# A graph-attention layer and a mixture-of-experts layer in one kernel: five changes in the order of issue

## The chip, the cores and the metric

The kernel runs on one NeuronCore of one Trainium2 chip. The metric is the device time of one execution in microseconds (us). A core has five engines with an instruction stream each: TensorE (PE in the profile, with PEld for its weight loads), VectorE (DVE), ScalarE (ACT), GpSimd (POOL) and SyncE (SP). They wait for each other through semaphores; in this kernel every wait and every order of instructions is written by hand. DMAs are issued by SP and ACT (the profile's hardware queues q1 and q10) and by POOL (its software queue q0).

## What is computed

```python
def reference(x, adj, W, a1, a2, Wr, br, W1, b1, W2, b2):
    # x: [1354, 512], adj: [1354, 1354], all weights float32, 8 experts
    xn = layernorm(x)
    h = xn @ W
    e = leaky_relu(h @ a1 + (h @ a2).T, 0.2)
    attention = softmax(where(adj > 0, e, -9e15), axis=1)
    x = x + relu(attention @ h)
    xn = layernorm(x)
    probs = softmax(xn @ Wr + br)
    gate, idx = max(probs), argmax(probs)          # top-1 routing
    pos = cumsum(one_hot(idx), axis=0)             # tokens past 168 of an expert are dropped
    expert_in[e, pos] = gate * xn
    out_e = relu(expert_in[e] @ W1[e] + b1[e]) @ W2[e] + b2[e]
    return x + gate * out_e[pos]
```

## The kernel before

The 1354 rows are 11 tiles of 128 (the last has 74). The kernel has three stages.

**Start and h.** `normal` (ACT, L456) normalizes a tile of x, `x_turn` (PE, L1161) transposes it into PSUM by four transposes, `x_high` (ACT, L465 and L469) copies it out, and for the first two tiles `h_raw` (PE, L1174) multiplies it in float32 with the first or second half of the weights, four matmuls each. Later tiles use `h_product` (PE, L1192), in which every operand is split into a high and a low part (`w_high`, ACT L492, and `w_low`, DVE L743). `spread_a` (PE, L1144) broadcasts the vector a1 or a2 over 128 rows by one matmul, from which `dots` (DVE, L736) forms W·a; the second half of `h_raw` waits for these. `spin` (PE, L1135) runs matmuls whose result nobody reads. In the first microseconds PE's order is: 8 spins, a1, tile 0's transposes, a2, tile 0's first half, tile 1's transposes.

**Attention.** One iteration t of the loop: PE transposes the next tile's probabilities (`p_turn`, L1240) in three groups of columns b = 0, 1, 2, and after each group runs a third of tile t's product (`attend`, L1254); after the third group it transposes the finished tile t-1 (`x2_turn`, L1264), and in between it computes the router's `logits` (L1275) of tile t-2. `logits(t)` waits for `x2_copy(t)` (ACT, L596), which waits for `x2_turn(t)`. For t = 2 `logits(0)` stands after the second third of the product, for later t after the first. ACT runs per iteration, in this order, `relu_out(t-1)` (L558), `x2_copy(t-2)`, `p_high` for group 0 (L569), the exponentials `exps(t+2)` (L589), `p_high` for group 1, `low_slope(t+3)` (L580), `p_high` for group 2 (L571, L572). DVE runs `p_low` for group 2 of tile t (L828, L830), `argument(t+2)` (L810, which `exps(t+2)` waits for), `p_low` for group 0 of tile t+1 (L825, which waits for `p_high` of the same), `sum_inverse` (L817), `penalty(t+3)` (L781), `stats2` (L842), `scores(t+3)` (L788) and `offsets(t+3)` (L796 to L803, which `low_slope(t+3)` waits for).

**Experts.** Tokens are gathered per expert e by an indirect DMA from the rows in DRAM: `gather_x1(e)` (POOL, L412), two DMAs of 84 rows for each expert. `prepare(e)` (DVE, L1088 and L1092) scales them, `in_turn(e)` (PE, L1440) transposes them, `first_layer` and `second_layer` (PE, L1448) multiply with W1[e] and W2[e], `out_turn` (PE, L1478) transposes back, `final` (DVE, L1114) adds, and `scatter_out` (POOL, L419) writes. PE's order for expert e is first layer of e, `in_turn(e+1)`, `out_turn(e-1)`, second layer of e. SP loads W1[e] and W2[e] (L294, L299), 1 MB each, into two buffers; the first such load in this stage, W1[2], waits for the landing of `gather_x1(2)`. POOL gathers experts 1, 2 and 0 in this order, and expert 0 only once expert 1's rows have landed.

## Time and profile before

| | us |
|---|---|
| median of 3 runs | 273.21 |
| lowest, highest | 273.18, 274.08 |
| the profiled execution, its time | 273.21 |
| the profiled execution, its span | 271.4 |
| PE busy | 259.2 (95%) |
| PE weight loads busy | 229.1 (84%) |
| DVE busy | 151.2 (56%) |
| ACT busy | 110.7 (41%) |
| POOL busy | 79.7 (29%) |

The span runs from the first to the last instruction of the profiled execution; 1.8 us of its time lie around it. PE is the engine with the most work. Its busy share says that it always has a matmul in flight, not that it works at its peak. A start at 78.80 in a row means 78.80 us after the span's start.

### The profile page before, as it was taken

The page shows a single profiled execution, that of the slowest core. Times are in us where ns is not written, and L with a number is a line of the kernel's source. Part 1 is how long each engine was busy: PE and PEld are TensorE (multiplying, and loading weights), DVE is VectorE, ACT ScalarE, POOL GpSimd, SP SyncE. Part 2 cuts the span into 40 slices and gives each one's busy share as a digit, 9 for nine tenths or more (in the row PEclk, how much of TensorE's full clock was granted, in tenths as well). Part 3 has the DMA queues.
Part 4 walks back from the last instruction along what each step waited for, and adds up shares of the span by engine and source line. Part 5 has one row for each costly group of instructions (what it writes and reads, how often), then busy time and mean ns, then how long its engine had stood idle before and what let it go on. Part 6 is the DMA issues. An engine that isn't in the chain of part 4 may idle for free.

```text
span 271.4 us, 4635 instructions
## 1 busy us (share of the span) xinstructions
PE 259.2 (95%) x1686; PEld 229.1 (84%) x1686; DVE 151.2 (56%) x386; ACT 110.7 (41%) x228; POOL 79.7 (29%) x107
## 2 busy tenths in 40 slices
PE   7989999999999999999999999989999999999990
PEld 2579999988888888888888877779999999999980
DVE  3947849996878986785752465714122432242131
ACT  2365785864766466357352121122323313213110
POOL 4224780000341332021021033445603152221122
PEclk9999999999999999999999999999999999999996
DMA  6991000221488898311220213115996879773001
GB/s 234 317 295 35 1 4 0 74 78 54 152 216 271 287 261 249 119 69 39 77 80 0 79 41 90 37 40 158 356 335 222 234 230 320 211 228 136 12 7 42
DMA packets 18201, 38.62 MB, mean 142 GB/s; under 512 B 2698, under 2 KB 3018, under 8 KB 18180
## 3 DMA queue, kind: packets, MB, share of 16 engines
q1 hardware_dynamic: 15188, 32.34, 37.1%
q0 software_dynamic: 2176, 4.80, 6.2%
q10 hardware_dynamic: 816, 1.21, 1.3%
q8 instruction: 12, 0.20, 0.3%
q14 instruction: 9, 0.07, 0.1%
HBM read 31.10 MB, written 8.31 MB: 145 GB/s over the span
## 4 chain that ended last, share of the span: by engine, by line
PE 89%; DVE 3%; POOL 3%; ACT 2%; issue 2%; POOLq 0%; DVEq 0%; ACTq 0%
PE bank L1254 31%; PE bank L1448 27%; PE bank L1192 5%; PE bank L1240 5%; PE bank L1174 3%; PE bank L1275 3%; PE bank L1478 2%; PE bank L1264 2%; PE bank L1440 2%; PE bank L1144 1%; PE bank L1135 1%; PE bank L1161 1%; PE bank L1349 1%; PE bank L1220 1%; POOL prob L367 1%
## 5 line engine op out<-in xcount | busy, mean ns | idle before, releaser
L1254 PE MATMUL bank<-h_hi,pt_lo 128*128 128x512 f32 (+3 forms) x121 | 50.4, 417 | 0.0
L1254 PE MATMUL bank<-h_lo,pt_hi 128*128 128x512 f32 (+3 forms) x121 | 47.8, 395 | 0.0
L1254 PE MATMUL bank<-h_hi,pt_hi 128*128 128x512 f32 (+3 forms) x121 | 47.7, 394 | 0.0
L1448 PE MATMUL bank<-adj_s,w 128*128 128x168 f32 x256 | 38.1, 306 | 1.1 <-ACT adj_s L660 0.9
L1448 PE MATMUL bank<-prob,w 128*128 128x168 f32 x256 | 38.3, 306 | 0.4 <-ACT prob L650 0.4
L1448 PEld LDWEIGHTS bank<-adj_s,w 128*128 128x128 f32 x256 | 36.7, 190 | 1.7 <-issue 1.7
L381 POOL TENSOR_TENSOR x_all<-x_all,w_raw 128x512 f32<-128x512 f32 x10 | 17.7, 1771 | 69.4 <-ACT w_raw L558 69.4
L1448 PEld LDWEIGHTS bank<-prob,w 128*128 128x128 f32 x256 | 36.9, 190 | 1.1 <-issue 1.1
L660 ACT ACTIVATE adj_s<-bank,b_cols 128x168 f32<-128x168 f32 x32 | 11.1, 398 | 41.9 <-PE bank L1448 41.9
L1254 PEld LDWEIGHTS bank<-h_hi,pt_hi 128*128 128x128 f32 (+3 forms) x121 | 22.2, 184 | 5.9
L1254 PEld LDWEIGHTS bank<-h_lo,pt_hi 128*128 128x128 f32 (+3 forms) x121 | 22.4, 185 | 4.4
L1254 PEld LDWEIGHTS bank<-h_hi,pt_lo 128*128 128x128 f32 (+3 forms) x121 | 22.3, 184 | 4.5
L1102 DVE TENSOR_SCALAR adj_s<-bank,b_cols 128x168 f32<-128x168 f32 x16 | 5.5, 388 | 31.2 <-PE bank L1448 31.2
L580 ACT ACTIVATE wide<-adj_s,off_b 128x1354 f32<-128x1354 f32 (+1 forms) x11 | 15.8, 1434 | 13.0 <-DVE off_b L803 13.0
L825 DVE TENSOR_TENSOR pt_lo<-bank,pt_hi 128x512 fp32r<-128x512 f32 (+1 forms) x22 | 14.6, 665 | 11.0 <-ACT pt_hi L569 11.0
L419 POOL DMA_INDIRECT out_dram<-x_all,dest x10 | 9.5, 947 | 33.3 <-DVE x_all L1114 31.8
L810 DVE SCALAR_TENSOR_TENSOR adj_s<-adj_s,off_a,wide 128x1354 f32<-128x1354 f32 (+1 forms) x11 | 17.8, 1619 | 0.9 <-ACT wide L580 0.9
L569 ACT ACTIVATE pt_hi<-bank 128x512 fp32r<-128x512 f32 (+1 forms) x22 | 12.6, 581 | 13.9 <-PE bank L1240 13.9
L1240 PE MATMUL bank<-ident,prob 128*128 128x128 f32 (+3 forms) x121 | 17.6, 271 | 0.0
L788 DVE CUSTOM_DVE_ANT_0 adj_s<-adj_s,wide 128x1354 f32<-128x1354 f32 (+1 forms) x11 | 17.1, 1553 | 0.6 <-ACT wide L511 0.5
L589 ACT ACTIVATE prob<-adj_s 128x1354 f32<-128x1354 f32 (+1 forms) x11 | 14.7, 1341 | 5.7 <-DVE adj_s L810 5.6
L1114 DVE SCALAR_TENSOR_TENSOR x_all<-bank,gate_s,x_all 84x512 f32<-84x512 f32 x10 | 7.0, 743 | 17.0 <-PE bank L1478 17.0
(153 smaller groups left out, 430.6 us busy)
## 6 DMA issues: line engine op xcount, KB each, us to landing
w<-in_L_ffn_W_dram SPq DMA_DIRECT2D x16, 1024.0 KB, 6.6
adj_s<-in_adj_dram SPq DMA_DIRECT2D x10, 677.0 KB, 4.9
x_rows<-x_all SPq DMA_DIRECT2D x10, 257.0 KB, 3.6
out_dram<-x_all SPq DMA_DIRECT2D x10, 256.0 KB
x_all<-in_x_dram SPq DMA_DIRECT2D x9, 256.0 KB, 4.9
w_raw<-in_L_gnn_W_dram ACTq DMA_DIRECT2D x4, 256.0 KB, 4.3
adj_s<-in_adj_dram SPq DMA_DIRECT2D x1, 391.4 KB
x_all<-x_rows,src POOLq DMA_INDIRECT x10, 6.6
```

Source lines behind the costliest of these rows:

```text
L381: pool.tensor_tensor(x_all[0:R, t, 0:D], x_all[0:R, t, 0:D], relu_s[0:R, :], ALU.add).then_inc(s_x1, 1)
L569: act.activation(pt_hi[:, par, k0:k1, 0:R], v[:, :, 0:R], ACT.Copy).then_inc(s_phi[b], 1)
L580: act.activation(score2[0:R, :], arg[t % 3][0:R, :], ACT.Identity, scale=SLOPE, bias=off_b[0:R, t % 2, :]).then_inc(s_low, 1)
L589: act.activation(prob[0:R, par, :], arg[t % 3][0:R, :], ACT.Exp, accum_out=rsum[0:R, par, :]).then_inc(s_prob, 1)
L660: ins = act.activation(hid[par][:, c, :], hid_ps[c // 2][:, (c % 2) * CAP:(c % 2 + 1) * CAP], ACT.Relu, bias=b_cols[:, 0, bass.ds(e * KC + ...
L788: dve.tensor_tensor_reduce(arg[t % 3][0:R, :], arg[t % 3][0:R, :], f2b[0:R, :], 1.0, LEAST, ALU.add, ALU.max, fmax[0:R, t % 2, :]).then_in ...
L810: dve.scalar_tensor_tensor(arg[t % 3][0:R, :], arg[t % 3][0:R, :], off_a[0:R, t % 2, :], score2[0:R, :], ALU.add, ALU.max).then_inc(s_arg, 1)
L825: dve.tensor_tensor(pt_lo[:, par, k0:k1, 0:R], v[:, :, 0:R], pt_hi[:, par, k0:k1, 0:R].bitcast(F32), ALU.subtract).then_inc(s_plo[b], 1)
L1192: ins = pe.matmul(h_ps[par][j][0:R, 0:c1 - c0], a[:, par, c, 0:R], w[:, c, c0:c1], start=(n == 0 and c == 0), stop=(n == 2 and c == KC - 1))
L1240: ins = pe.transpose((pt_ps if t else pt0_ps)[b][0:K, o:o + R], prob[0:R, par, k * P:k * P + K], ident[0:R, 0:R])
L1254: ins = pe.matmul(o_ps[par][0:R, :], p[0:K, par, k, 0:R], h[0:K, k, :], start=(k == 0 and n == 0), stop=(k == NT - 1 and n == 2))
L1448: ins = pe.matmul(ps[f // 2][:, (f % 2) * CAP:(f % 2 + 1) * CAP], w[:, c, f * P:(f + 1) * P], v[:, c, :], start=(c == 0), stop=(c == KC - 1))
```

## The change

Five places change; no instruction is added to or taken from the computation, but PE runs 10 spins at the start where it ran 8.

- SP waits for the landing of `gather_x1(1)` where it waited for that of `gather_x1(2)`, ahead of the weight loads of experts 2 to 7.
- POOL issues `gather_x1(2)` behind `gather_x1(0)`, as the first round of the loop that issues the later experts' gathers.
- ACT runs `w_high(1)` ahead of `normal(2)`.
- DVE runs `p_low` for group 0 of tile t+1 ahead of `argument(t+2)`, in each round of the attention loop.
- PE runs 4 spins, both broadcasts, 6 spins and then tile 0's transposes. And `logits(0)` stands after the first third of tile 2's product, as it does for all others.

```diff
--- before.py
+++ after.py
@@ -318,7 +318,7 @@
                 if 1 <= t <= 4:
                     (load_w1, load_w2)[(t - 1) % 2]((t - 1) // 2, (t - 1) // 2)
 
-            sp.wait_ge(s_x1g[2], 32)
+            sp.wait_ge(s_x1g[1], 32)
             sweep(sp, load_expert, 0, 0, E, start=2)
 
             sp.wait_ge(s_end[0], 32 * (E // 2))
@@ -424,12 +424,11 @@
             pool.wait_ge(s_rows[1], 16 * (NT - EARLY))
             pool.wait_ge(s_src, 1)
             gather_x1(1)
-            gather_x1(2)
             pool.wait_ge(s_x1g[1], 32)
             pool.wait_ge(s_xg, 2)
             gather_x1(0)
             pool.wait_ge(s_dest, 1)
-            for e in range(3, E + 2):
+            for e in range(2, E + 2):
                 if e >= 4:
                     scatter_out(e - 4)
                 if e < E:
@@ -514,8 +513,8 @@
             normal(1)
             w_high(0)
             x_high(1)
+            w_high(1)
             normal(2)
-            w_high(1)
             normal(3)
             x_high(2)
             h_high(0)
@@ -1025,9 +1024,9 @@
             for t in range(1, NT - 1):
                 par = t % 2
                 p_low(t, par, 2)
+                p_low(t + 1, 1 - par, 0)
                 if t + 2 < NT:
                     argument(t + 2)
-                p_low(t + 1, 1 - par, 0)
                 sum_inverse(t + 1, 1 - par)
                 if t + 3 < NT:
                     penalty(t + 3)
@@ -1135,14 +1134,15 @@
                     pe.matmul(hid_ps[0][:, :], ones[:, :], ones[:, :].unsqueeze(1).broadcast_to([P, 4, P]),
                               start=True, stop=True)
 
-            spin(8)
+            spin(4)
             pe.wait_ge(s_const, 3)
 
-            def spread_a(i):
-
-                pe.wait_ge(s_a[i], 16)
-                pe.matmul(row_ps[i][:, :], half[0:1, :].broadcast_to([1, P]), a_rows[:, i, :], start=True,
-                          stop=True).then_inc(s_ab, 1)
+            def spread_a():
+
+                for i in range(2):
+                    pe.wait_ge(s_a[i], 16)
+                    pe.matmul(row_ps[i][:, :], half[0:1, :].broadcast_to([1, P]), a_rows[:, i, :], start=True,
+                              stop=True).then_inc(s_ab, 1)
 
             def x_turn(t):
                 R, par = rows(t), t % 2
@@ -1351,9 +1351,9 @@
                 if t == NT - 1 and c1 == KC:
                     ins.then_inc(s_gt, 1)
 
-            spread_a(0)
+            spread_a()
+            spin(6)
             x_turn(0)
-            spread_a(1)
             h_raw(0, 0)
             x_turn(1)
             h_raw(1, 0)
@@ -1401,12 +1401,9 @@
                 par = t % 2
                 p_turn(t + 1, 1 - par, 0)
                 attend(t, par, 0)
-                if t > 2:
-                    logits(t - 2, par)
+                logits(t - 2, par)
                 p_turn(t + 1, 1 - par, 1)
                 attend(t, par, 1)
-                if t == 2:
-                    logits(0, 0)
                 if t == NT - 2:
                     positions(0)
                 p_turn(t + 1, 1 - par, 2)
```

PE at the start of the program (`ones` is the spin, `vecs,half` a broadcast, `ident,w` the transposes of a tile, `w_raw,x2t` the first products), before:

```order
L1135 MATMUL bank<-ones 128x512 x8
L1144 MATMUL bank<-vecs,half 128x512
L1161 MATMUL bank<-ident,w 128x128 x4
L1144 MATMUL bank<-vecs,half 128x512
L1174 MATMUL bank<-w_raw,x2t 128x256 x4
```

and now:

```order
L1134 MATMUL bank<-ones 128x512 x4
L1144 MATMUL bank<-vecs,half 128x512 x2
L1134 MATMUL bank<-ones 128x512 x6
L1161 MATMUL bank<-ident,w 128x128 x4
L1174 MATMUL bank<-w_raw,x2t 128x256 x4
```

The second broadcast has moved ahead of tile 0's transposes, and six spins stand between them.

DVE in an iteration of the attention loop (`pt_lo` is `p_low`, 128x256 and 74x128 its group 2, 128x512 its group 0; the row with `off_a,wide` is `argument`), before:

```order
L828 TENSOR_TENSOR pt_lo<-bank,pt_hi 128x256
L830 TENSOR_TENSOR pt_lo<-bank,pt_hi 74x128
L810 SCALAR_TENSOR_TENSOR adj_s<-adj_s,off_a,wide 128x1354
L825 TENSOR_TENSOR pt_lo<-bank,pt_hi 128x512
L817 RECIPROCAL rinv<-rsum 128x1
L781 TENSOR_SCALAR adj_s<-adj_s 128x1354
```

and now:

```order
L827 TENSOR_TENSOR pt_lo<-bank,pt_hi 128x256
L829 TENSOR_TENSOR pt_lo<-bank,pt_hi 74x128
L824 TENSOR_TENSOR pt_lo<-bank,pt_hi 128x512
L809 SCALAR_TENSOR_TENSOR adj_s<-adj_s,off_a,wide 128x1354
L816 RECIPROCAL rinv<-rsum 128x1
L780 TENSOR_SCALAR adj_s<-adj_s 128x1354
```

`p_low` of group 0 and `argument` have changed places.

POOL in the expert stage (`wide` takes the rows of experts 0 and 1, `vecs` those of expert 2, `x_all` those of experts 3 to 7), before:

```order
L412 DMA wide<-x_rows,src 84x514 [waits s_src,s_rows1,s_out]
L412 DMA wide<-x_rows,src 84x514
L412 DMA vecs<-x_rows,src 84x514 x2
L412 DMA wide<-x_rows,src 84x514 [waits s_xg,s_x1g1]
L412 DMA wide<-x_rows,src 84x514
L412 DMA x_all<-x_rows,src 84x514 [waits s_gt,s_dest]
L412 DMA x_all<-x_rows,src 84x514
```

and now:

```order
L412 DMA wide<-x_rows,src 84x514 [waits s_src,s_rows1,s_out]
L412 DMA wide<-x_rows,src 84x514
L412 DMA wide<-x_rows,src 84x514 [waits s_xg,s_x1g1]
L412 DMA wide<-x_rows,src 84x514
L412 DMA vecs<-x_rows,src 84x514 [waits s_gt,s_dest]
L412 DMA vecs<-x_rows,src 84x514
L412 DMA x_all<-x_rows,src 84x514 [waits s_gt]
L412 DMA x_all<-x_rows,src 84x514
```

The two gathers into `vecs` have moved behind those that wait for the landing of expert 1's rows (`s_x1g1`).

## Rows read from the trace of the kernel before

**Rows 1.** The page: the chain of work that ended last, share of the span by engine.
```profile
PE 89%; DVE 3%; POOL 3%; ACT 2%; issue 2%; POOLq 0%; DVEq 0%; ACTq 0%
```

**Rows 2.** Timeline, 0 to 20 us: start, duration, engine, line, operation, [idle before <- releaser].
```profile
1.37 3.60 PE L1135 MATMUL bank<-ones 128*128 128x512 bf16 x8 [1.37 <-POOL ones L333]
...
4.93 0.69 DVE L694 BATCH_NORM_STATS2 stat<-x_all 128x6 f32<-128x512 f32 x1 [0.26 <-DMA x_all<-in_x_dram]
...
5.00 2.04 PE L1144 MATMUL bank<-vecs,half 1*128 1x512 f32 x2
...
6.97 1.12 PE L1161 MATMUL bank<-ident,w 128*128 128x128 f32 x4
...
8.02 2.07 PE L1144 MATMUL bank<-vecs,half 1*128 1x512 f32 x2
...
8.62 0.80 ACT L456 ACTIVATE w<-x_all,shift,rstd 128x512 f32<-128x512 f32 x1
...
9.33 1.05 ACT L492 ACTIVATE w_hi<-w_raw 128x1024 fp32r<-128x1024 f32 x1
...
10.02 3.78 PE L1174 MATMUL bank<-w_raw,x2t 128*128 128x256 f32 x8
...
13.60 0.69 PE L1161 MATMUL bank<-ident,w 128*128 128x128 f32 x4
...
14.32 0.60 ACT L465 ACTIVATE x2t<-bank 128x512 f32<-128x512 f32 x1 [3.95 <-PE bank L1161]
...
14.97 3.73 PE L1174 MATMUL bank<-w_raw,x2t 128*128 128x256 f32 x16 [0.69 <-ACT x2t L465]
```

**Rows 3.** Busy time by window: window, length, then each engine (count), PEclk, DMA, GB/s.
```profile
8.00:10.00 2.00, 2.00 (x3) 0.50 (x2) 2.00 (x7) 1.87 (x3) 0.00 (x0) 1.00 0.88 299
```

**Rows 4.** Timeline, 69 to 79 us: attention loop, iterations 1 and 2, DVE and ACT.
```profile
69.97 1.63 DVE L810 SCALAR_TENSOR_TENSOR adj_s<-adj_s,off_a,wide 128x1354 f32<-128x1354 f32 x1 [0.53 <-ACT wide L580]
...
70.40 0.59 ACT L569 ACTIVATE pt_hi<-bank 128x512 fp32r<-128x512 f32 x1
...
71.52 0.69 DVE L825 TENSOR_TENSOR pt_lo<-bank,pt_hi 128x512 fp32r<-128x512 f32 x1
...
76.42 1.43 ACT L580 ACTIVATE wide<-adj_s,off_b 128x1354 f32<-128x1354 f32 x1 [2.87 <-DVE off_b L803]
...
78.74 0.59 ACT L596 ACTIVATE x2t<-bank 128x512 f32<-128x512 f32 x1
```

**Rows 5.** Chain of work in order of time: start, duration, engine, tile, line, count.
```profile
78.80 0.44 PE bank L1240 x4
```

**Rows 6.** Timeline, 87 to 89 us: the copy and the logits one iteration later.
```profile
87.40 0.59 ACT L596 ACTIVATE x2t<-bank 128x512 f32<-128x512 f32 x1
...
88.81 0.95 PE L1275 MATMUL bank<-wr_s,x2t 128*128 128x8 f32 x8
```

**Rows 7.** Timeline, 184 to 194 us: gathers, weight load and expert 1's end.
```profile
184.75 0.16 DVE L1088 TENSOR_TENSOR scale_s<-wide,gate_s 84x2 f32<-84x2 f32 x1 [5.46 <-DMA wide<-x_rows,src]
184.95 1.01 DVE L1092 TENSOR_SCALAR w_raw<-wide,scale_s 84x512 f32<-84x512 f32 x2
185.05 1.03 POOL L412 DMA_INDIRECT wide<-x_rows,src  x1 [0.30 <-issue]
...
187.24 0.42 SPq L294 DMA_DIRECT2D w<-in_L_ffn_W_dram  x1
...
189.16 0.95 POOL L412 DMA_INDIRECT x_all<-x_rows,src  x1 [1.82 <-PE bank L1440]
...
193.93 0.74 PE L1440 MATMUL bank<-ident,w_raw 84*128 84x84 f32 x8
```

**Rows 8.** DMA issued from 183.5 to 184.5 us, with the median us to landing.
```profile
vecs<-x_rows,src POOLq DMA_INDIRECT x1, 3.1
```

**Rows 9.** DMA issued from 189 to 190 us, with the median us to landing.
```profile
x_all<-x_rows,src POOLq DMA_INDIRECT x1, 7.0
```

**Rows 10.** DMA queues from 190 to 191 us: packets, MB, share of 16 engines.
```profile
q1 hardware_dynamic: 200, 0.41, 105.0%
```

## The prediction

> **What bounds the kernel now.** Read first the page's chain of work that ended last [rows 1]: 89% of the span is PE, and from 15 us on PE hardly ever stands still. An engine that is full sets the time, so what an edit saves on ACT, DVE or POOL is worth nothing by itself, and the question for each edit is whether it lets PE start sooner or makes it wait. Then read the timeline at the three places where PE is not simply full: its start [rows 2], the second iteration of the attention loop, where the first logits stand [rows 4, 5], and the first experts, where rows come by DMA [rows 7]. Because PE is full behind each, a delay there is carried to the end and delays add up.
>
> **The start of PE.** Eight spins take 3.60 us from 1.37 on [rows 2], 0.43 us for 512 columns: that is the 1.2 GHz level. The granted clock reads 1.00 in that part of the trace [rows 3] and doesn't show the level; the pace of the matmuls does. Broadcasts (2.04 us each), tile 0's transposes (1.12) and the first half product (10.02 to 13.4, 8 records in 3.78) are at the same level. From about 13.4 PE runs at 2.4 GHz: 16 records of the same product take 3.73 us [rows 2], so one half product costs 1.7 to 1.9 us there and four transposes 0.45.
>
> After the change: the four spins end at about 3.1. The first broadcast may go as soon as a1 has landed. No row shows that landing; its DMA was issued just behind that of x's second tile, which landed by 4.93 [rows 2]. The bounds are 3.1 and 5.0; I take 4.4, near the upper one, since that tile is the nearest row. Two broadcasts of 2.04 bring PE to 8.5, six spins of 0.43 to 11.0, tile 0's transposes of 1.12 to 12.1. ACT's copy (0.60, and 0.1 for the two hand-overs) lets the first product begin at 12.8, where it began at 10.02. Here I choose that the clock rises at 13.4 as it does now. Then 0.6 us of the product run at the low level and the rest in 1.4, to 14.8; tile 1's transposes end at 15.3, its copy at 15.9, and the next product begins at 15.95 where it began at 14.97 [rows 2]. **Term 1: +0.9 us**, rounded down for a somewhat earlier landing. The ends: if PE has the high level when the broadcasts end at 8.5, six spins cost 1.3, the transposes 0.45, copy 0.7, product 1.7, transposes 0.45, copy 0.7, together 13.8: -1.2. If it has it only after tile 0's product, that product lasts 12.8 to 16.2, transposes and copy follow, and the next begins at 17.5: +2.5.
>
> The Trainium skill, "TensorE: Matmul & The Clock Gate", Part 1, says that the throttled state is the default and activity releases it. By that the six spins, which stand right ahead of real work, would bring the high level sooner than now, and the term would lean to its lower end; the trace shows eight spins in a row that did not raise it.
>
> **ACT's order.** `w_high(1)` (as long as `w_high(0)`, 1.05 [rows 2]) goes ahead of `normal(2)` (0.80). Tile 1's copy ends at 15.9, so `normal(2)` ends at 17.8, and PE comes to tile 2's transposes after two half products, 3.4 us behind 15.95, at 19.4. The cover is 1.6 us of matmuls; term 0. Were it gone, the cost would be at most the 1.05 moved ahead.
>
> **DVE's order and the first logits.** The copy `x2_copy(0)` starts at 78.74 and takes 0.59, to 79.33 [rows 4]. Today `logits(0)` stands one group of transposes and one third of the product later and is covered. In its new place PE arrives when the first third of tile 2's product is done, where today the transposes begin at 78.80 [rows 5]. Alone this move costs 79.33 - 78.80 = 0.5 us, and nothing is removed elsewhere.
>
> The DVE edit makes the copy later. In iteration 1 `argument(3)` starts at 69.97 and `p_low` of group 0 at 71.52. In the new order `p_low` comes first, but its `p_high` on ACT runs from 70.40 to 70.99 [rows 4]; DVE would stand until 71.0 and then has both to do, so all behind them, penalty, scores and offsets, is 71.0 - 69.97 = 1.05 us later. What waits for the offsets is `low_slope(4)` at 76.42 (idle before it 2.87, released by `off_b`) [rows 4], and behind it in ACT's order stand `p_high`, `relu_out(1)` and `x2_copy(0)`. That copy ends at 80.4, and PE stalls for 1.6. DVE may win a little of it back in other idle time: **term 2: +1.5 us**, from 0.5 (DVE's idle is absorbed) to 1.9. One iteration on the copy ends at 87.99 and the logits start at 88.81 [rows 6]: 0.8 of cover, to which the stall adds its own 1.6, so I count no second stall. The later `argument` and exponentials are still read by transposes of the next iteration, more than 1.05 us on; 0.
>
> **Gathers and weights.** The gather of expert 1 has landed at 184.75, when `prepare(1)` begins, and POOL issues expert 0's at 185.05 [rows 7]. It waits for that same landing, so it stays where it is. Each further DMA costs POOL about 1.3 (1.03 and an idle 0.30), so expert 2's gathers start at 187.7 and 189.0, where today they stand two issues ahead of 185.05. `prepare(2)` needs both: one scale and two products, 1.2 us in `prepare(1)` (184.75 to 185.96). PE wants the result at 193.93 [rows 7]. How long does a gather take? Issued into empty queues 3.1 [rows 8]; beside weights, at 189.16, 7.0 [rows 9], and from 190 to 191 the hardware queue moves everything, with no row for the software queue at all [rows 10]. Landing is thus between 192.1 and 196.0, the result between 193.3 and 197.3, and the cost between 0 and 3.3. The second row is nearer in time and place. But the weights too move: W1[2], issued at 187.24 [rows 7] on the landing of expert 2's gather, would be issued at about 184.8, and its traffic ends up to 2.4 earlier, while four gathers queue instead of two. I take a landing at 194.7 and so **term 3: +2.0 us**. The earlier W1[2] itself gains nothing: no PE wait on a weight is in the trace. Behind POOL's moved gathers queue those of expert 3 (one issue later, needed one expert later) and the scatter of expert 0; both have room. `final(0)` is late with `prepare(2)`, but PE's next `out_turn` is a whole first layer away.
>
> **Sum.** 0.9 + 0 + 1.5 + 2.0 = 4.4 us on the execution of 273.21 (span 271.4 and 1.8 around it), which is also the median: **277.6**. For its own terms' ends the likeliest case runs from 276.0 to 279.4.
>
> **The rivals.**
> 1. The gathers share the DMA engines with the weights, so that expert 2's land by 192.7 and term 3 is 0. For it: gathers into free queues take 3.1 [rows 8]. Against it: 7.0 beside weights [rows 9]. 273.21 + 2.4 = 275.6. The Trainium skill, "DMA: Bandwidth & Descriptors", section "SWDGE vs HWDGE vs iDMA", says that software and hardware queues differ inside an engine and that it goes round-robin between them; that is this rival. By that rule, the trace disagrees in the microsecond of rows 10.
> 2. The clock rises only after tile 0's product, since PE stands still for 0.7 between the transposes and the product: term 1 is 2.5, the time 279.2. For it: now, too, the level came only at the end of tile 0's product [rows 2]. Against it: spins and transposes are activity too.
> 3. The other side: the high level comes with the six spins, term 1 is -1.2; it decides from a rise by 9 us. With the gathers landed by 192.7 and the logits at their lower 0.5, the sum is -0.7: 272.5, not slower. For it: the spins now stand against real work; against it: eight of them did nothing.
> 4. The change doesn't do what it says: the broadcasts wait for PE's old pace, DVE's wait falls into idle time that I took for busy, and nothing reaches PE: 273.2.
>
> **Chances.** Forecast 0.47; rival 1 0.20; rival 2 0.15; rival 3 0.09; rival 4 0.05; worse than all (a gather over 7 us beside a late clock, above 280) 0.04. The range goes from 274.0 to 280.0: it takes in the forecast and the rivals 1 and 2 with their terms' spread, and leaves out 3, 4 and the worst. A measurement of this kernel can tell about 0.5%, 1.4 us, from no change: faster (below 271.8) 0.04, being the tail of rival 3; same (to 274.6) 0.15, from rivals 3 and 4 and the lower edge of rival 1; slower 0.81.
>
> **What would show it.** Term 1: the start of the second tile's product, 14.97 now, at about 15.9, and the pace of the spins and transposes at the two levels. Term 2: a PE wait on ACT's `x2t` copy at the first logits near 79.8, 1.5 long, and DVE idle ahead of `p_low` in each iteration. Term 3: a PE wait ahead of expert 2's transposes, released by DVE's `w_raw`, with DVE waiting for the DMA into `vecs`. Wrong would be: no wait at the logits, or a gather for expert 2 that lands within 4 us.

## The result, and the profile after

| | us |
|---|---|
| before, median of 4 runs | 273.19 (270.95 to 274.08) |
| after, median of 4 runs | 282.71 (281.39 to 284.98) |
| ratio after to before | 1.037, 95% interval 1.028 to 1.0461 |
| profiled execution of after, its time and span | 283.06 and 281.3 |
| predicted | 277.6 (274.0 to 280.0) |

The change makes the kernel slower by 3.7%. The direction was right and the size was not: 282.7 lies above the range. To read single numbers below it helps to know that executions of the kernel before fall into three groups, near 271.0, 273.2 and 275.8 (11, 11 and 3 of 25 that were timed beside one set of experiments); the profile shown of before is one of the middle group, and the last section shows where the groups part.

PE is still the full engine, but it no longer always has work. This is the page of the kernel after, the line on the chain that answers to [rows 1]; PE had 89% before, and DMA was not among the engines there:

```profile
PE 75%; issue 5%; DVE 5%; DMA 4%; POOL 4%; ACT 4%; POOLq 0%; DVEq 0%; SPq 0%; ACTq 0%
```

Where PE waits stands in the list of waits of PE, after: engine, what waits, for whom, us in total, times, longest.

```profile
PE bank L1437 <- DVE w_raw L1091: 4.4, 1, 4.4
PE bank L1144 <- DMA vecs<-in_L_gnn_a_dram: 1.8, 1, 1.8
...
PE bank L1275 <- ACT x2t L595: 1.3, 1, 1.3
```

The first, second and last of these are the three places that the prediction named. None of the three is in the same list of before. A chain of marks tells how much each place costs. I take instructions that stand in both kernels and compare their starts:

| mark | before | after | later by | added since the mark above |
|---|---|---|---|---|
| second tile's first product (L1174) | 14.97 | 15.84 | 0.87 | 0.87 |
| attention loop, first `p_turn` behind `x2_turn(1)` | 85.74 | 89.77 | 4.03 | 3.16 |
| first layer of expert 1 | 189.27 | 193.31 | 4.04 | 0.01 |
| first layer of expert 2 | 199.59 | 209.44 | 9.85 | 5.81 |
| end of the span | 271.4 | 281.3 | 9.9 | 0.05 |

The marks of before, from its chain (the first line is the middle third of tile 2's product, for later) and its timeline:

```profile
79.24 2.80 PE bank L1254 x12
...
85.74 0.43 PE bank L1240 x4
```

```profile
189.27 4.82 PE L1448 MATMUL bank<-prob,w 128*128 128x168 f32 x32
...
199.59 4.72 PE L1448 MATMUL bank<-prob,w 128*128 128x168 f32 x32
```

So three places carry all of it, and the 104 us between the second and the third mark, and the 72 behind the fourth, are as long as before.

**The start.** Timeline of the kernel after, PE, 0 to 16 us (to be laid beside [rows 2]):

```profile
5.07 3.75 PE L1144 MATMUL bank<-vecs,half 1*128 1x512 f32 x4 [1.80 <-DMA vecs<-in_L_gnn_a_dram]
...
8.75 2.74 PE L1134 MATMUL bank<-ones 128*128 128x512 bf16 x6
...
11.28 0.76 PE L1161 MATMUL bank<-ident,w 128*128 128x128 f32 x4
...
12.73 2.00 PE L1174 MATMUL bank<-w_raw,x2t 128*128 128x256 f32 x8 [0.69 <-ACT x2t L464]
...
15.84 3.73 PE L1174 MATMUL bank<-w_raw,x2t 128*128 128x256 f32 x16 [0.69 <-ACT x2t L464]
```

The four spins that now come first (1.38, 1.89 long) end at 3.3, and PE stands for 1.8 us until a1 has landed; that is the bound of 5.0 and not the 4.4 that I took. The six spins still go at the low level (8.75 to 11.28, 0.42 each); tile 0's transposes take 0.76, between the 0.45 and the 1.12 of the two levels, and its product 2.00. The clock thus rises near 11.5, two microseconds earlier than I had it. The two deviations cancel, and the next product starts 0.87 later, where +0.9 was predicted.

**The first logits.** Chain of work of the kernel after, in order of time (start, duration, engine, tile, line, count):

```profile
80.47 0.49 ACT x2t L595
81.01 1.06 PE bank L1275 x8
...
82.56 4.34 PE bank L1254 x12
...
89.77 0.44 PE bank L1240 x4
```

The logits (L1275) now stand behind ACT's copy; PE waits 1.3 us for it. They take 1.06 where those whose copy is there in time take 0.79. But the largest part stands in the next of these lines: the middle third of tile 2's product, 12 matmuls, takes 4.34; it is 2.80 in the kernel before, and about 2.8 in every later iteration. The busy time by window of the same kernel says why (window, length, each engine with its count, then PEclk, DMA share, GB/s):

```profile
82.00:83.00 1.00, 1.00 (x8) 0.91 (x8) 1.00 (x2) 0.00 (x0) 0.00 (x0) 1.00 0.82 225
83.00:84.00 1.00, 1.00 (x5) 0.79 (x4) 1.00 (x3) 0.27 (x1) 0.00 (x0) 0.64 0.89 317
84.00:85.00 1.00, 1.00 (x3) 0.79 (x3) 1.00 (x2) 1.00 (x2) 0.00 (x0) 0.50 0.69 268
...
86.00:87.00 1.00, 1.00 (x7) 0.74 (x5) 0.93 (x6) 0.00 (x0) 0.03 (x1) 0.66 0.99 196
...
204.00:205.00 1.00, 1.00 (x6) 1.00 (x5) 0.00 (x0) 0.56 (x2) 0.95 (x1) 0.50 0.65 229
```

From about 83.3 to 86.7 PE has the lower of its two levels, 1.2 GHz, although it is busy without a gap. That began some 2 us behind the end of the wait. 1.3 for the wait, 0.3 for the logits and 1.5 for the slow product make the 3.16. The last of these rows is from the expert stage, where the same happens behind the other wait (0.50 from 203 to 206).

**The experts.** Timeline of the kernel after, 189 to 210 us (to be laid beside [rows 7]):

```profile
189.05 1.10 POOL L412 DMA_INDIRECT wide<-x_rows,src  x1 [2.79 <-DMA wide<-x_rows,src]
189.11 0.42 SPq L294 DMA_DIRECT2D w<-in_L_ffn_W_dram  x1
...
191.83 0.41 SPq L299 DMA_DIRECT2D w<-in_L_ffn_W_dram  x1
...
192.98 0.96 POOL L412 DMA_INDIRECT vecs<-x_rows,src  x1 [0.30 <-issue]
...
193.31 4.83 PE L1445 MATMUL bank<-prob,w 128*128 128x168 f32 x32
...
201.26 0.16 DVE L1087 TENSOR_TENSOR scale_s<-vecs,gate_s 84x2 f32<-84x2 f32 x1 [8.73 <-DMA vecs<-x_rows,src]
...
202.51 1.21 PE L1437 MATMUL bank<-ident,w_raw 84*128 84x84 f32 x8 [4.38 <-DVE w_raw L1091]
203.52 6.08 PE L1445 MATMUL bank<-adj_s,w 128*128 128x168 f32 x32
...
209.44 4.72 PE L1445 MATMUL bank<-prob,w 128*128 128x168 f32 x32
```

Gathers and the first weight load start off together when expert 1's rows have landed (189.05 and 189.11), and expert 2's gathers (191.72 and 192.98) stand third and fourth in POOL's queue, with 2 MB of weights beside them. The second one lands at 201.2, 8.2 us after its issue. PE waits 4.4 us, and then runs most of the transposes and the first 2.7 us of a second layer, to about 206.2, at 0.50 of the clock. By the starts the wait is worth 4.5 (from the first layer to the transposes 9.20 where it was 4.66) and the lower level 1.3 (from there to the next first layer 6.93 where it was 5.66).

### The profile page after: what moved, and what is told of

It is laid out like the page before. It is cut to its first block, busy times and chain, and to the rows that moved or that the text cites. A ratio compares the mean times of both kernels' runs of the same rounds, so it can differ in the third digit from the quotient of the medians.

```text
span 281.3 us, 4639 instructions
## 1 busy us (share of the span) xinstructions
PE 261.1 (93%) x1688; PEld 230.8 (82%) x1688; DVE 150.4 (53%) x386; ACT 110.5 (39%) x228; POOL 74.7 (27%) x107
## 4 chain that ended last, share of the span: by engine, by line
PE 75%; issue 5%; DVE 5%; DMA 4%; POOL 4%; ACT 4%; POOLq 0%; DVEq 0%; SPq 0%; ACTq 0%
PE bank L1254 26%; PE bank L1445 22%; PE bank L1192 5%; PE bank L1240 4%; PE bank L1275 3%; DMA vecs<-x_rows,src 3%; PE bank L1174 3%; PE bank L1475 2%; PE bank L1264 2%; PE bank L1437 1%; PE bank L1144 1%; DVE adj_s L809 1%; POOL wide L412 1%; DMA vecs<-in_L_gnn_a_dram 1%; PE bank L1161 1%
## 5 line engine op out<-in xcount | busy, mean ns | idle before, releaser
L1254 PE MATMUL bank<-h_hi,pt_lo 128*128 128x512 f32 (+3 forms) x121 | 51.0, 421 | 0.0
L1254 PE MATMUL bank<-h_lo,pt_hi 128*128 128x512 f32 (+3 forms) x121 | 48.5, 401 | 0.0
L1254 PE MATMUL bank<-h_hi,pt_hi 128*128 128x512 f32 (+3 forms) x121 | 48.4, 400 | 0.0
L1445 PE MATMUL bank<-adj_s,w 128*128 128x168 f32 x256 | 39.4, 313 | 0.9 <-ACT adj_s L659 0.9
L1445 PEld LDWEIGHTS bank<-adj_s,w 128*128 128x128 f32 x256 | 38.1, 196 | 1.3 <-issue 1.3
L381 POOL TENSOR_TENSOR x_all<-x_all,w_raw 128x512 f32<-128x512 f32 x10 | 12.7, 1273 | 63.5 <-ACT w_raw L557 63.5
L386 POOL TENSOR_TENSOR x_all<-ve,half 128x1 f32<-128x1 f32 (+1 forms) x11 | 6.2, 561 | 46.5 <-DVE ve L848 46.4
```

Of the source, the lines that this page charges most:

```text
L381: pool.tensor_tensor(x_all[0:R, t, 0:D], x_all[0:R, t, 0:D], relu_s[0:R, :], ALU.add).then_inc(s_x1, 1)
L1254: ins = pe.matmul(o_ps[par][0:R, :], p[0:K, par, k, 0:R], h[0:K, k, :], start=(k == 0 and n == 0), stop=(k == NT - 1 and n == 2))
L1445: ins = pe.matmul(ps[f // 2][:, (f % 2) * CAP:(f % 2 + 1) * CAP], w[:, c, f * P:(f + 1) * P], v[:, c, :], start=(c == 0), stop=(c == KC - 1))
```

## The experiments

### Three parts, each alone

The first question was whether the three marks really belong to three separate edits. Each of these kernels is the kernel before with one part of the change.

**e3_start**, PE's order at the start:

```diff
-            spin(8)
+            spin(4)
...
             spread_a(0)
-            x_turn(0)
             spread_a(1)
+            spin(6)
+            x_turn(0)
             h_raw(0, 0)
```

> The kernel before with the edit of PE's start only: 4 spins, both broadcasts, 6 spins, tile 0's transposes. Theory: the second tile's product starts 0.9 us later and all behind it too; 274.1. Rival (when the level rises differs from execution to execution, so that the edit gains on average by having spins right ahead of the product): 272.5 to 273.2, with the product at 14.0 to 15.0.

Measured: 274.42 (274.11 to 276.73, 4 runs; ratio 1.0121, 1.004 to 1.0202), the profiled span 272.4, 1.0 above that of before. PE's timeline of this kernel:

```profile
15.87 2.43 PE L1174 MATMUL bank<-w_raw,x2t 128*128 128x256 f32 x10 [0.69 <-ACT x2t L465]
```

The wait for a1 is 1.9 here (1.8 in after), tile 0's product starts at 12.75 and takes 2.00, the second product starts at 15.87. Term 1 stands on its own, against an execution of before of the middle group. Over all executions the edit costs more, 1.2% or about 3.3 us (the interval goes from 1.1 to 5.5): none of the four is near 271, where 6 of the 13 of before beside it lie.

**e2_loop_both**, DVE's order and the logits:

```diff
                 p_low(t, par, 2)
+                p_low(t + 1, 1 - par, 0)
                 if t + 2 < NT:
                     argument(t + 2)
-                p_low(t + 1, 1 - par, 0)
...
                 attend(t, par, 0)
-                if t > 2:
-                    logits(t - 2, par)
+                logits(t - 2, par)
                 p_turn(t + 1, 1 - par, 1)
                 attend(t, par, 1)
-                if t == 2:
-                    logits(0, 0)
```

> The kernel before with the two edits of the attention loop: p_low of group 0 ahead of the argument on DVE, and the first logits after the first third of tile 2's product. Theory: PE waits 1.3 us for the copy x2t, and the pause is followed by a stretch at the lower level that costs 1.8 us more; 273.2 + 3.1 = 276.3. Rival (the lower level there came by chance, not from the pause): only the wait is paid, 274.5.

Measured: 276.46 (272.6 to 277.17, 4 runs). In the chain of its profile (span 274.4):

```profile
81.52 4.35 PE bank L1254 x12
```

The wait is 1.3 and the slow third is there again, at a granted clock of 0.50 from 82 to 85. Counted from the second product's start (14.82) to the `p_turn` behind `x2_turn(1)` (88.74) it is 73.92, where before has 70.77: +3.15, what the whole change shows. So neither the start nor the gathers are needed for it. The run of 272.6 can't have paid all of that; e10_after_old_wait below shows how that can be.

**e1_gathers**, SP's wait and POOL's order:

```diff
-            sp.wait_ge(s_x1g[2], 32)
+            sp.wait_ge(s_x1g[1], 32)
...
             gather_x1(1)
-            gather_x1(2)
             pool.wait_ge(s_x1g[1], 32)
...
-            for e in range(3, E + 2):
+            for e in range(2, E + 2):
```

> The kernel before with two edits only: POOL's gathers of expert 2 behind those of expert 0, and SP's wait on the landing of expert 1's gather. Theory (the costs stand alone and add up): the whole difference of the expert stage comes from these, a PE wait of about 4.4 us ahead of expert 2's transposes and a further 1.4 us because the matmuls behind it run at the lower level; 273.2 + 5.8 = 279.0. Rival (the wait is that long only because the earlier parts of the change moved the DMAs against each other): a wait of 2 us as forecast, no fall of the clock, 275.2.

Measured: 278.29 (276.18 to 280.38, 4 runs; ratio 1.0209, 1.0129 to 1.0289), the profiled span 278.6. Timeline of this kernel:

```profile
189.02 0.96 POOL L412 DMA_INDIRECT vecs<-x_rows,src  x1 [0.30 <-issue]
...
198.33 1.38 PE L1439 MATMUL bank<-ident,w_raw 84*128 84x84 f32 x8 [4.21 <-DVE w_raw L1091]
...
199.50 7.43 PE L1447 MATMUL bank<-adj_s,w 128*128 128x168 f32 x32
```

Expert 2's first gather is issued at 187.75. A wait of 4.2 without any delay ahead of it, a landing 8.0 after the issue, and a second layer of 7.43 us where it takes 4.82 before: the clock reads 0.50 from 199 to 204. From first layer to first layer it is 17.5 us (189.29 to 206.77) where before has 10.3, so this execution pays 7.2 and the profile of after 5.8. The wait is alike in both; what differs is how long the lower level lasts. The profiled execution, 280.38, is the slowest of the four, so 7.2 is an upper end; the ratio gives 2.1%, or 5.7 us, for the others.

Start 1.0, loop 3.15 and gathers 5.7 add up to 9.85, with the 7.2 of the slowest execution to 11.35, and the profile of after is 9.9 above that of before. To within that spread the parts don't help or hurt each other.

### Which edit of a pair costs

**e4_logits** moves the logits alone:

```diff
                 attend(t, par, 0)
-                if t > 2:
-                    logits(t - 2, par)
+                logits(t - 2, par)
                 p_turn(t + 1, 1 - par, 1)
                 attend(t, par, 1)
-                if t == 2:
-                    logits(0, 0)
```

> The kernel before with the first logits after the first third of tile 2's product, DVE's order left alone. Theory: the copy ends at 79.33 and PE is there at 78.80, so PE waits 0.5 us and the pause is too short to lower the clock; 273.7. Rival (any pause at this place lowers the clock): 0.5 + 1.5 to 1.8, 275.3.

Measured: 273.11 (271.73 to 275.25, 10 runs; ratio 1.0049, 1.0002 to 1.0096). From PE's waits and from the chain of this kernel:

```profile
PE bank L1275 <- ACT x2t L596: 0.6, 1, 0.6
```

```profile
77.03 1.06 PE bank L1275 x8
...
78.58 2.80 PE bank L1254 x12
```

The wait is 0.6 (0.5 was worked out), the logits are again 0.27 longer than where the copy is early, and the product behind takes its 2.80. From the second product's start (12.60) to the `p_turn` at 84.25 it is 71.65, +0.9 against before.

**e7_dve_order** moves `p_low` ahead of `argument` alone:

```diff
                 p_low(t, par, 2)
+                p_low(t + 1, 1 - par, 0)
                 if t + 2 < NT:
                     argument(t + 2)
-                p_low(t + 1, 1 - par, 0)
```

> The kernel before with DVE's order alone: p_low of group 0 ahead of the argument, the first logits where they were. Theory: the copy x2t ends at about 80.4 and PE reaches the logits at 82.0, so nothing waits; 273.2, and DVE's idle time ahead of p_low grows by about 1 us an iteration without cost. Rival (the later exponentials or the later low_slope reach PE): a PE wait on ACT in the loop, 0.3 us or more an iteration, 275 or more.

Measured: 271.99 (271.73 to 274.86, 10 runs; ratio 1.0028, 0.9983 to 1.0073). The median can't tell this from nothing. The chain of its profile can, and there my expectation of nothing missed:

```profile
87.24 1.06 PE bank L1275 x8
```

Here the logits of tile 0 stand in their old place and are covered, but those of tile 1, one iteration on, now wait 0.6 us for their copy. I had counted 0.8 of cover there [rows 6] as enough. From the second product's start (12.67) to the `p_turn` at 88.30 it is 75.63, 0.84 above the 74.79 of before (14.97 to 89.76). The delays add up: counted from the second product, the copy of tile 0 starts 0.7 us later than in before (64.49 for 63.77) and that of tile 1 1.5 later (73.93 for 72.43), more than its cover of 0.8. With the logits moved, the stall at tile 0 itself gives the copies time, and no second wait appears.

So both edits of the loop pair cost little alone, 0.9 and 0.8 in their profiles. Together they make the one wait of 1.3, with what may follow it.

**e5_pool_order** and **e6_sp_wait** split the gather pair. e5_pool_order:

```diff
             gather_x1(1)
-            gather_x1(2)
             pool.wait_ge(s_x1g[1], 32)
...
-            for e in range(3, E + 2):
+            for e in range(2, E + 2):
```

> The kernel before with POOL's order alone: expert 2's gathers behind expert 0's; SP still waits for the landing of expert 2's gather. Now no weight load is in flight while expert 2's rows come. Theory (the hardware queue's weight traffic holds the gathers up): they land within 3.5 us of their issue, PE doesn't wait ahead of expert 2's transposes, and W1[2] is issued only about 192.2, which may cost up to 1.5 us at expert 2's first layer; 273.2 to 274.7, stage by stage against the kernel before. Rival (four gathers one behind the other are slow by themselves): landing after 7 to 8 us, a PE wait of 3 to 4 us, 277 to 279.

Measured: 273.01 (270.77 to 275.92, 10 runs; ratio 1.0014, 0.9968 to 1.0061). Its timeline:

```profile
191.69 0.16 DVE L1087 TENSOR_TENSOR scale_s<-vecs,gate_s 84x2 f32<-84x2 f32 x1 [3.49 <-DMA vecs<-x_rows,src]
192.01 0.42 SPq L294 DMA_DIRECT2D w<-in_L_ffn_W_dram  x1
```

e6_sp_wait:

```diff
-            sp.wait_ge(s_x1g[2], 32)
+            sp.wait_ge(s_x1g[1], 32)
```

> The kernel before with SP's wait alone: W1[2] is issued once expert 1's rows have landed, POOL's order as before. Theory: expert 2's gathers are issued at 182.5 and 183.8, ahead of the weight traffic, and land as now; expert 0's second gather comes late, which only the vector engine sees; no PE wait, 273.2. Rival (any weight load issued earlier starves the gathers under way): a PE wait ahead of expert 2's transposes of 1 us or more.

Measured: 273.19 (270.9 to 275.81, 10 runs; ratio 0.9993, 0.9946 to 1.004). Its timeline:

```profile
189.00 0.96 POOL L412 DMA_INDIRECT wide<-x_rows,src  x1 [0.31 <-issue]
...
194.80 1.41 DVE L1114 SCALAR_TENSOR_TENSOR wide<-bank,gate_s,wide 84x512 f32<-84x512 f32 x2 [2.60 <-DMA wide<-x_rows,src]
```

Neither costs anything that can be measured: the intervals reach 0.6% at most, and from expert 1's first layer to expert 2's it is 10.32 (188.98 to 199.30) and 10.31 (191.87 to 202.18), where before has 10.32. In the first, expert 2's second gather is issued as late as in e1_gathers (188.60, there 189.02), and four gathers stand one behind the other as there, but SP still holds the weights back until they have landed: the queues are free, a gather lands 3.1 us after its issue, and the weights that come 4.8 us later than before (192.01 for 187.24) are covered. In the second, expert 2's gathers (185.12 and 186.38) are ahead of the weights (187.39), DVE has their rows by 191.00, and it is expert 0's that are slow; DVE's `final` waits 2.6 us for them, and nobody on PE does. Only together do expert 2's gathers meet the weights. **The old wait of SP was what kept the queues free for the gathers.**

### What the waits drag behind them

**e9_gather_spins** is e1_gathers with 18 spins ahead of PE's wait for expert 2's rows, into a PSUM bank that the transposes overwrite:

```diff
             def in_turn(e, par):
-                pe.wait_ge(s_xg, e * 2 + 2)
                 after(pe, s_gxt, e, 1)
+                if isinstance(e, int) and e == 2:
+                    spin(18, gx_ps[0])
+                pe.wait_ge(s_xg, e * 2 + 2)
```

> Both edits of the gathers and the weight load as in e1_gathers, and 18 spins into a free bank ahead of the wait for expert 2's rows, so that PE works in the pause. Theory: PE still comes 4.2 us late to expert 2's transposes, but the transposes and the second layer of expert 1 behind them run at the higher level (0.6 and 4.8 us, not 1.0 and 6.1 to 7.4); 1.5 to 3 us less than e1_gathers in the same stage. Rival (those matmuls are slow because of the DMA traffic of that moment): 6 us or more for that layer again.

Measured: 276.61 (276.39 to 279.33, 4 runs; ratio 1.0173, 1.0102 to 1.0244), the profiled span 274.9. Its timeline:

```profile
193.91 4.05 PE L1134 MATMUL bank<-ones 128*128 128x512 bf16 x18
...
198.46 4.79 PE L1449 MATMUL bank<-adj_s,w 128*128 128x168 f32 x32
...
203.09 4.72 PE L1449 MATMUL bank<-prob,w 128*128 128x168 f32 x32
```

The rows come half a microsecond earlier (DVE starts on them at 196.57, at 197.08 in e1_gathers), and PE does nothing useful in between. But the granted clock stays at 1.00, the transposes take 0.80 and the second layer 4.79. First layer to first layer is 13.8 us (189.25 to 203.09): 3.5 above before, where e1_gathers is 7.2 and after 5.8 above. I had expected 1.5 to 3 less than e1_gathers; it is 3.7, about 0.5 of it from the earlier rows. From the start of the transposes to the next first layer, where only the level differs, it is 5.27 here (from 197.82), 6.93 in after and 8.44 in e1_gathers: the lower level is worth 1.7 and 3.2 there. (Before has 5.66 for this stretch, with an idle 0.25 in it; against that the 6.93 are 1.3 more.) In this profile giving PE something to do avoided the loss. The DMA traffic is not what slows the layer: 209 GB/s ran beside the layer here (198.5 to 203 us), 174 beside the slow one of e1_gathers (199.5 to 204). The times alone don't tell the two kernels apart: those of e1_gathers begin at 276.18, and the intervals overlap. The Trainium skill, "TensorE: Matmul & The Clock Gate", Part 1, has it that the throttled state is the default and activity releases it; this run agrees, with 0.50 behind the idle wait and 1.00 behind the filled one.

**e8_loop_spins** tries the same at the logits, on top of e2_loop_both:

```diff
                 R = rows(t)
-                pe.wait_ge(s_x2, t + 1)
                 if t == 0:
                     pe.wait_ge(s_wrc, 1)
+                    spin(6, logit_ps)
+                pe.wait_ge(s_x2, t + 1)
```

> Both loop edits as in e2_loop_both, and six spins into the logits' bank ahead of the wait for the copy, so that PE works in the pause. Theory (the pause of 1.3 us lowers the clock): the wait falls to about 0 and no stretch behind it is at the lower level; the stretch from tile 2's first third to the end of its product is 1.3 to 1.6 us longer than in the kernel before, not 3.1. Rival (the level falls there for another reason, such as the small logits matmuls): it is still 3 us longer.

Measured: 276.43 (274.93 to 277.26, 4 runs; ratio 1.0174, 1.01 to 1.0248). The chain of its profile (span 273.9):

```profile
79.64 1.31 PE bank L1135 x6
...
82.50 2.79 PE bank L1254 x12
```

No slow product. From 79.64 to the `x2_turn` at 87.73 it is 8.09, where the same stretch of before (78.80 to 85.30) is 6.50: +1.6, half of e2_loop_both's. The median does not tell the two apart: it is that of e2_loop_both (276.46). And the next run takes some of the proof away.

**e10_after_old_wait** is the kernel after with SP's old wait:

```diff
-            sp.wait_ge(s_x1g[1], 32)
+            sp.wait_ge(s_x1g[2], 32)
```

> The changed kernel with one line put back: SP waits for the landing of expert 2's gather ahead of W1[2]. Theory (POOL's order costs only together with the earlier weight load): the 4.4 us wait ahead of expert 2's transposes is gone, 282.7 - 5.8 = 276.9. Rival (the wait stays since in the changed kernel the stages meet otherwise): above 280.

Measured: 278.88 (278.23 to 279.99, 4 runs; ratio to before 1.0239, 1.0181 to 1.0298), 3.8 below after. The profiled span is 276.5. Its waits have none on `w_raw`; expert 2's second gather lands 3.1 after its issue, as in e5_pool_order. From expert 1's first layer to expert 2's it is 10.31 (194.36 to 204.67), where before has 10.32 and after 16.13, so the whole 5.8 are gone in this profile. That settles the gather pair inside the whole change. The times fell by less than the 5.8 that I expected, since the other two places held a surprise each. PE's timeline:

```profile
13.15 3.78 PE L1174 MATMUL bank<-w_raw,x2t 128*128 128x256 f32 x8 [0.69 <-ACT x2t L464]
...
18.47 3.73 PE L1174 MATMUL bank<-w_raw,x2t 128*128 128x256 f32 x16 [0.69 <-ACT x2t L464]
```

and the chain at the logits, behind a wait of the same 1.3 us:

```profile
85.16 2.79 PE bank L1254 x12
```

At the start the clock rose only behind tile 0's product, which took 3.78, and the next one starts 3.5 later than before. At the logits the product takes 2.79: the same wait without spins, and no lower level. From 18.47 to the `p_turn` at 90.82 it is 72.35, +1.6 against before. 3.5 and 1.6 are 5.1, just what the span is longer (276.5 to 271.4).

So the lower level did not come each time that PE stood for 1.3 us; it came in two of three profiles in which PE was idle there, and never behind the 0.6 of e4_logits and e7_dve_order. Nor did it come behind two waits in the first 24 us, of 1.5 in e12_16_spins and 1.6 in e11_product_first (both below; the granted clock stays at 1.00 to 40 us). That is two of five. e8_loop_spins, one profile, can't tell spins from luck. The mean granted clock of the other executions leans to the pause, without showing it: in e10_after_old_wait the two executions near 278.2 have 0.995 and the two of 279.5 and 280.0 have 0.986, as if half of them had lost the level; in e8_loop_spins the three that were not profiled all have 0.994. What decides is open; with the gathers, both idle waits, of 4.2 and 4.4, were followed by it.

### Is there a faster version?

**e11_product_first** takes the other road at the start, tile 0's product ahead of the second broadcast:

```diff
             x_turn(0)
-            spread_a(1)
             h_raw(0, 0)
+            spread_a(1)
             x_turn(1)
```

> The kernel before with the second broadcast behind tile 0's first half product instead of ahead of it, the opposite direction of the change. Theory (PE's start is bound by the low level until real products have run): the product starts 1.3 us earlier at 8.8, the level rises sooner, but the broadcast then keeps PE and the second half of the weights' dots come 3 to 4 us later, which the other half products hide only in part; 272 to 275. Rival: nothing waits for the dots and it is 1 to 1.5 us faster than before, 271.5.

**e12_16_spins** doubles the spins:

```diff
-            spin(8)
+            spin(16)
```

> The kernel before with 16 spins at the start instead of 8. Theory (whether the eight spins bring the higher level before the broadcasts differs between executions, and this makes the three groups of times near 271, 273.2 and 275.8): with 16 the level rises within the spins each time; broadcasts take 1.1 us each, the third-half products begin at 12.2 to 13.7, all executions lie within about 1 us and the median is 270.5 to 272. Rival (the groups have another cause): the groups stay, each 2 to 3 us later for the added spins.

Measured: e11_product_first 275.45 (273.69 to 276.6, 6 runs; ratio 1.0104, 1.0052 to 1.0157), 1% slower, just above the 272 to 275 that I expected; e12_16_spins 272.85 (271.91 to 273.6, 12 runs; ratio 1.0011, 0.9978 to 1.0045), the same, where I had expected a median of 270.5 to 272. PE's timeline of e12_16_spins:

```profile
1.37 5.80 PE L1135 MATMUL bank<-ones 128*128 128x512 bf16 x16 [1.37 <-POOL ones L333]
7.11 1.12 PE L1144 MATMUL bank<-vecs,half 1*128 1x512 f32 x2
...
12.91 3.73 PE L1174 MATMUL bank<-w_raw,x2t 128*128 128x256 f32 x16 [0.69 <-ACT x2t L465]
...
21.62 0.74 PE L1192 MATMUL bank<-w_hi,xt_hi 128*128 128x256 f32 x4 [1.47 <-DVE f L729]
```

The 16 spins take 5.80. The broadcasts behind them go at the higher level (1.12 for 2.04), tile 0's product takes 1.99, and the second product starts 2.06 earlier than in the profile of before. Then PE waits 1.5 us for DVE's copy of `f` at 21.62, and most of the gain is gone. What this wait comes from is DVE's work on the broadcasts, the dots, and the statistics behind them: it starts at 8.26, when the first broadcast is done, where before has 7.08, so the added spins delay it. In e11_product_first the second broadcast is the late one (DVE starts on it at 13.72, 10.36 before), and the same wait is 1.6 long. The chain does not stop PE where the broadcasts are early: e4_logits starts on them at 6.29, has its second product at 12.60, and waits 0.4 for `f`, as before does. So what both show is that time won on PE by putting a broadcast off is mostly given back. No version that I tried beats the kernel before; what 16 spins do is to take the spread away.

## Why the prediction missed

- **Term 1, the start, +0.9.** Measured 0.87, and 1.0 alone. Of its inputs, the landing of a1 (4.4 taken, 5.1 measured) and the rise of the clock (13.4 taken, near 11.5 measured) were both wrong and cancelled. Rival 2, the rise behind tile 0's product, gave 17.5 for the next product; it is no fiction, since e10_after_old_wait has it at 18.47. Rival 3 had the high level come early; none of the three profiles with 4 and 6 spins (after, e3_start, e10_after_old_wait) shows that, and it is some executions of the kernel before that have it (below).
- **ACT's order, 0.** No wait of PE on tile 2's or a later tile's copy is in the profile. From the second product to the first `p_turn` of the attention stage it is 36.85 in after (15.84 to 52.69), 36.82 in e3_start (15.87 to 52.69), which leaves ACT as it was, and 36.83 in before (14.97 to 51.80). It was not run alone.
- **Term 2, the logits, +1.5 (0.5 to 1.9).** The step that was worked out is right in size, in part by two errors that cancel: the copy came 0.75 later and not 1.05, so that the wait is 1.3 for 1.6, and the logits are 0.3 longer; together 1.6 in e10_after_old_wait. **The step that failed is the one that isn't there:** a wait of a PE that has been full for 60 us can be followed by the lower level. It cost 1.5 in the profile of after (4.34 for 2.80) and in e2_loop_both (4.35), and made the term 3.16, above its upper end. A second error is in the cover of the next iteration's logits [rows 6]: 0.8 is not enough where the delays of DVE add up from one iteration to the next, as e7_dve_order shows; the stall at tile 0 hid it.
- **The middle, 0.** 0.01 and 0.05 between the marks.
- **Term 3, the gathers, +2.0 (0 to 3.3).** The mechanism, its place and who waits for whom were right; the size was not. The term had a landing 5.7 us after the second issue, between 3.1 and 7.0; measured was 8.2 (8.0 in e1_gathers). [Rows 9] were no upper bound. That gather had two weight loads issued ahead of it as well (187.24 and 187.79), but it was the first in its own queue; expert 2's stand third and fourth of four gathers, behind two that have not landed. Measured from its issue, 2.5 more than the term had. And behind the wait the lower level again, which the term did not have: 1.3 in after, more in e1_gathers. 2.0 + 2.5 + 1.3 are the 5.8.
- **Rival 1, queues that share evenly.** It is refuted at the moment that counts. The queues of the kernel after, 190 to 193 us (queue, packets, MB, share of 16 engines):

```profile
q1 hardware_dynamic: 366, 0.75, 89.3%
```

There is no row for q0, though POOL had issued expert 0's first gather at 189.05. A gather into free queues has landed 3.1 after its issue [rows 8], and the one issued at 183.92 in this kernel shows in q0 from 185 to 186. From 194 on the two do share, with q0 at 50.2% from 194 to 196 and at 27.1% from 196 to 198. The Trainium skill, "DMA: Bandwidth & Descriptors", section "SWDGE vs HWDGE vs iDMA", tells of engines that go round-robin between the two kinds; the trace disagrees from 190 to 193, if the gather's packets were ready by then as those of the earlier one were, and is in line with it later.
- **Rival 4, nothing reaches PE,** and **rival 3, slightly faster,** are refuted by the result.

In sum: 4.4 were predicted and 9.9 measured in the profile. 2.5 of the difference are the gather's landing, 1.3 and 1.5 the lower clock behind two waits; the rest is rounding. Either error alone would have brought the forecast of 277.6 just past the range's end of 280.0 (280.1 and 280.4). One sum in the prediction does not come out: with term 1 at 0.9, the ends of the other two terms give 274.6 to 279.3 for the likeliest case, not 276.0 to 279.4.

## What to carry to other kernels

When an engine is full, a wait that an edit adds is not priced by its length alone: look in the profile at the granted clock for some microseconds behind each wait that is there already, and add what it costs to the upper end of the range. Here the kernel before would not have told: its longest wait behind the start is 0.9, and the clock is 1.00 from 14 to 266 us. A wait longer than any that the profile has is a case that it doesn't show. A wait that seems to hold back a load for no reason may be what keeps a queue free for small, late gathers; before it is moved earlier, ask which transfers will then be in flight together, and count all that stand ahead in the same queue. And try edits that touch one resource together as well as apart, since the gather pair cost nothing one by one, and the loop pair 0.8 and 0.9.

## What the runs showed of the hardware

- **Three groups of executions of one kernel.** The 25 times of the kernel before lie at 270.7 to 271.2 (11), 272.9 to 274.2 (11) and 275.8 (3). Three of the nine profiles whose first microseconds have the same instructions as before show where the groups part. Before: 14.97 for the second product, the level rising within or behind tile 0's product [rows 2]. e4_logits, timeline:

```profile
5.01 1.24 PE L1144 MATMUL bank<-vecs,half 1*128 1x512 f32 x2
...
12.60 3.73 PE L1174 MATMUL bank<-w_raw,x2t 128*128 128x256 f32 x16 [0.69 <-ACT x2t L465]
```

  and e6_sp_wait, timeline:

```profile
15.49 5.83 PE L1174 MATMUL bank<-w_raw,x2t 128*128 128x256 f32 x16 [0.69 <-ACT x2t L465]
```

  The eight spins raise the clock in some executions (broadcasts of 1.24 us; of the nine, e4_logits, e7_dve_order and e8_loop_spins) and in others not (2.04). The early rise is lost again each time: in e4_logits the granted clock is 0.50 from 9 to 12 us and tile 0's product takes 3.09, in e7_dve_order it takes 3.46 and in e8_loop_spins 3.78, where e12_16_spins has 1.99. The 2.4 us between 12.60 and 14.97 are about the distance of the first two groups. In e6_sp_wait, an execution of 275.81, the 16 records that take 3.73 at the higher level take 5.83, so they began at the low one. 16 spins bring the higher level to the broadcasts in the profile, and the 12 times then lie within 1.7 us, 271.9 to 273.6, where the 25 of the kernel before lie within 5.1. The new order with 4 and 6 spins never had the early rise in its three profiles (15.84, 15.87, 18.47).
- **A level lost behind a wait lasts for microseconds,** 3 to 4 in after and e2_loop_both, 6 to 7 in e1_gathers (its slowest execution), even where PE is full again at once. In after it set in some 2 us behind the wait of 1.3 (ended at 81.0, low from 83.3); in e1_gathers, behind one of 4.2, it was there at once (0.53 from 198 to 199).
- **The logits cost 1.06 us where they start as soon as their copy is there, and 0.79 where it has been there for some time.** 1.06 stands in the chain of each of six profiles, also in that of e8_loop_spins, where spins run ahead of them, until 0.05 behind the end of the copy. The larger part is overlap: in the chain a piece begins where the one ahead ends, and without a wait the logits start 0.16 us before that (81.87 in before, the product ahead ends at 82.03). From the logits' start to that of the transposes behind them it is 0.81 in before (81.87 to 82.68) and 0.91 in after (81.01 to 81.92). Where that 0.1 comes from was not tried.
- **A gather of 84 rows lands after 3.1, 5.8, 7.0 or 8.2 us,** by what stands in the queues beside and ahead of it: 3.1 into free queues, 5.8 (e6_sp_wait) and 7.0 [rows 9] beside weights, 8.2 also behind two gathers that wait. The software queue can get nothing for 3 us (190 to 193 in after) while the hardware queue moves weights.
